# Layer norm of a prefix: its small steps moved to GpSimd and done per tile, its first loads halved

### What is the reference?

```python
xn = _layernorm(x)                               # (x - mean) / sqrt(var + 1e-5), x is (2, 8192, 1024)
Q, K, V = heads(xn @ Wq + bq), heads(xn @ Wk + bk), heads(xn @ Wv + bv)
scores = einsum('bhsd,bhtd->bhst', Q, K) / 8
mask = where(s - t >= 0, 0.99 ** (s - t), 0)
retained = einsum('bhst,bhtd->bhsd', scores * mask, V)
s = (_layernorm(retained) * gamma + beta) * sigmoid(xn @ Wg + bg) @ Wo + bo
g = silu(gelu(xn @ w1 + b1) @ w2 + b2)
return x + s * g
```

### What does the change do?

The square root, the reciprocal and the two products go from ScalarE and VectorE to GpSimd. Per tile GpSimd does three steps of one element per partition: variance plus epsilon times a constant, that to the power of -0.5, and the bias from mean and scale. There are no groups any more: each tile has its own steps, statistics have their own columns, and VectorE does the statistics alone. ScalarE's first table is that of the sigmoid in place of that of the square root. The first eight prefix tiles are loaded one by one (512 KB each), the others in pairs as before. GpSimd issues the loads of Wv, the biases and Wk from inside its loop, behind the steps of tiles 20 and 22.

```diff
 sp_prog:
-        e.dma_start(out=xpb[0][:, 0:1024], in_=xpre[:, 0:1024]).then_inc(l_x0, 16)
-        e.dma_start(out=cS[:, :], in_=cst[:, :]).then_inc(l_cst, 16)
-        e.dma_start(out=xpb[0][:, 1024:2048], in_=xpre[:, 1024:2048]).then_inc(l_xp[0], 16)
-        for pr in range(1, NPP):
-            xpre_pair(pr)
+        for j in range(NSL):
+            e.dma_start(out=xpb[j // 2][:, 1024 * (j % 2):1024 * (j % 2) + 1024],
+                        in_=xpre[:, 1024 * j:1024 * j + 1024]).then_inc(l_xt1[j], 16)
+            if j == 0:
+                e.dma_start(out=cS[:, :], in_=cst[:, :]).then_inc(l_cst, 16)
+        for pr in range(NSL // 2, NPP):
+            e.dma_start(out=xpb[pr], in_=xpre[:, 2048 * pr:2048 * pr + 2048]
...
 pool_prog:
-        e.wait_ge(l_xp[NPP - 2], 16)
-        e.dma_start(out=W3[:, 0:8192], in_=Wv[:, :]).then_inc(l_wv, 16)
-        e.dma_start(out=HB[:, 8192:10240], in_=bkv[:, :]).then_inc(l_bkv, 16)
-        e.dma_start(out=W3[:, 8192:16384], in_=Wk[:, :]).then_inc(l_wk, 16)
+        e.wait_ge(l_cst, 16)
+        for j in range(NPT + 2):
+            e.wait_ge(d_ve, j + 1)
+            e.tensor_scalar(rs[:, j:j + 1], mvp[:, 2 * j + 1:2 * j + 2], EPS,
+                            cS[:, C_IS + j:C_IS + j + 1], ALU.add, ALU.mult).then_inc(g_nw, 1)
+            e.wait_ge(g_nw, 2 * j + 1)
+            e.tensor_tensor(scA[:, j:j + 1], rs[:, j:j + 1], cS[:, C_MH:C_MH + 1],
+                            ALU.pow).then_inc(g_nw, 1)
+            e.wait_ge(g_nw, 2 * j + 2)
+            e.tensor_scalar(biA[:, j:j + 1], mvp[:, 2 * j:2 * j + 1], -1.0, scA[:, j:j + 1],
+                            ALU.mult, ALU.mult).then_inc(g_xs, 1)
+            if j == NPT - 4:
+                e.wait_ge(l_xp[-2], 16)
+                e.dma_start(out=W3[:, 0:8192], in_=Wv[:, :]).then_inc(l_wv, 16)
+            if j == NPT - 2:
+                e.dma_start(out=HB[:, 8192:10240], in_=bkv[:, :]).then_inc(l_bkv, 16)
+                e.dma_start(out=W3[:, 8192:16384], in_=Wk[:, :]).then_inc(l_wk, 16)
...
 dve_prog:
-        for b in range(len(BN)):
...
+        for j in range(NPT + 2):
...
+            step(v.bn_stats(bnst[:, 12 * k:12 * k + 6], src[:, 0:512]))
+            step(v.bn_stats(bnst[:, 12 * k + 6:12 * k + 12], src[:, 512:1024]))
+            after_step()
+            v.bn_aggr(mvp[:, 2 * j:2 * j + 2], bnst[:, 12 * k:12 * k + 12]).then_inc(d_ve, 1)
...
 act_prog:
-        a.activation(warm[:, :], warm[:, :], AF.Sqrt)
-        for b in range(len(BN)):
...
+        a.activation(warm[:, :], warm[:, :], AF.Sigmoid)
+        for j in range(NPT):
+            a.wait_ge(g_xs, j + 1)
+            a.activation(XH(j, 0, 1024),
+                         xpb[j // 2][:, 1024 * (j % 2):1024 * (j % 2) + 1024],
+                         AF.Identity, bias=biA[:, j:j + 1], scale=scA[:, j:j + 1]
+                         ).then_inc(a_xh, 1)
```

More of the change, by code:

```diff
@@ L20 @@
 NPP = NPT // 2
+NSL = 8
 DM = 1024
@@ L30 @@
 NGF = 4
-C_SQ, C_SUM, C_KD, C_EPS, C_BQ, C_BK, C_B1, C_E, C_TRI, C_ID = 0, 26, 27, 28, 29, 37, 45, 77, 78, 206
-NCC = C_ID + 64
+C_SQ, C_SUM, C_KD, C_EPS, C_BQ, C_BK, C_B1, C_MH, C_TRI, C_ID = 0, 26, 27, 28, 29, 37, 45, 77, 78, 206
+C_IS = C_ID + 64
+NCC = C_IS + NPT + 2
 def build_nc():
@@ L82, in build_nc @@
     mv = SB("mv", [128, 20], F32)
+    mvp = SB("mvp", [128, 2 * NPT + 4], F32)
+    rs = SB("rs", [128, NPT + 2], F32)
     scA = SB("scA", [128, NPT + NC], F32)
@@ L185, in build_nc @@
     l_b2 = SEM("b2_in")
-    l_xp = [SEM("xpre%d_in" % k) for k in range(NPP)]
-    l_x0 = SEM("xpre_first_in")
+    l_xt1 = [SEM("xpre_tile%d_in" % k) for k in range(NSL)]
+    l_xp = [SEM("xpre_pair%d_in" % k) for k in range(NSL // 2, NPP)]
     l_xs = [SEM("xseg0_in"), SEM("xseg1_in")]
@@ L210, in build_nc @@
     d_ch = SEM("dve_chain")
-    d_nw = SEM("scale_step")
     d_ve = SEM("variances")
-    d_xs = SEM("prefix_stats")
     d_ln = SEM("xseg_stats")
@@ L223, in build_nc @@
     d_z, d_u, d_w, d_o = SEM("z_evicted"), SEM("u_step"), SEM("w_step"), SEM("out_ready")
-    a_rs = SEM("root_ready")
     a_xh = SEM("prefix_tiles")
@@ L231, in build_nc @@
     a_h, a_th = SEM("gelu_ready"), SEM("tanh_ready")
+    g_nw = SEM("scale_step")
+    g_xs = SEM("prefix_scales")
     g_ms, g_mb = SEM("zeroed"), SEM("mb_ready")
@@ L237, in sp_prog @@
     def sp_prog(e):
-        def xpre_pair(pr):
-            e.dma_start(out=xpb[pr], in_=xpre[:, 2048 * pr:2048 * pr + 2048]
-                        ).then_inc(l_xp[pr], 16)
-        e.dma_start(out=xpb[0][:, 0:1024], in_=xpre[:, 0:1024]).then_inc(l_x0, 16)
-        e.dma_start(out=cS[:, :], in_=cst[:, :]).then_inc(l_cst, 16)
-        e.dma_start(out=xpb[0][:, 1024:2048], in_=xpre[:, 1024:2048]).then_inc(l_xp[0], 16)
-        for pr in range(1, NPP):
-            xpre_pair(pr)
+        for j in range(NSL):
[4 more added lines that the diff above has]
+        for pr in range(NSL // 2, NPP):
+            e.dma_start(out=xpb[pr], in_=xpre[:, 2048 * pr:2048 * pr + 2048]
+                        ).then_inc(l_xp[pr - NSL // 2], 16)
         def x_chunk(c):
@@ L352, in pool_prog @@
                 e.tensor_tensor(sstg[o % 2], sstg[o % 2], boS, ALU.add).then_inc(g_s, 1)
-    BN = [1, 1, 2, 2, 3, 3, 4, 4, 4, 2]
-    B0 = [sum(BN[:b]) for b in range(len(BN))]
     def dve_prog(v):
@@ L375, in bn @@
             step(v.bn_aggr(mv[:, 2 * k:2 * k + 2], bnst[:, 12 * k:12 * k + 12]))
[L377 to L381, removed]
         def rsqrt(cs):
@@ L400, in rsqrt @@
             after_step()
[L402 to L417, removed]
@@ L421, in dve_prog @@
-        v.memset(warm[:, :], 1.0).then_inc(d_wm, 1)
-        for b in range(len(BN)):
[L423 to L454, removed]
@@ new lines, in dve_prog @@
+        v.memset(warm[:, :], 1.0).then_inc(d_wm, 1)
+        for j in range(NPT + 2):
+            k = j % 4
+            if j >= NPT:
+                v.wait_ge(l_xs[j - NPT], 16)
+                src = xg[j - NPT]
+            else:
+                if j < NSL:
+                    v.wait_ge(l_xt1[j], 16)
+                elif j % 2 == 0:
+                    v.wait_ge(l_xp[(j - NSL) // 2], 16)
+                src = xpb[j // 2][:, 1024 * (j % 2):1024 * (j % 2) + 1024]
+            step(v.bn_stats(bnst[:, 12 * k:12 * k + 6], src[:, 0:512]))
+            step(v.bn_stats(bnst[:, 12 * k + 6:12 * k + 12], src[:, 512:1024]))
+            after_step()
+            v.bn_aggr(mvp[:, 2 * j:2 * j + 2], bnst[:, 12 * k:12 * k + 12]).then_inc(d_ve, 1)
+            if j == 0:
@@ L455, in dve_prog @@
                 v.wait_ge(l_cst, 16)
                 v.tensor_copy(cB[:, :], cS[:, C_SQ:C_SQ + NPT]).then_inc(d_cb, 1)
-            if b == 0 or b == len(BN) - 1:
-                for n in range(1, 4):
-                    scale_step(b, n)
         v.wait_ge(p_m, 1)
@@ L649, in xnorm @@
             if c < 2:
-                a.wait_ge(d_xs, NPT + 2)
+                a.wait_ge(g_xs, NPT + 2)
             else:
@@ L1228, in core_inputs @@
         colT(inputs["L0_attn_bk"], NDM), colT(inputs["L0_ffn_b1"], NDH),
-        np.full((128, 1), EPS, f32), tri, ident], axis=1)
+        np.full((128, 1), -0.5, f32), tri, ident,
+        (1.0 / np.where(c > 0.0, c, 1.0)).reshape(NPT, 128).T.astype(f32),
+        np.ones((128, 2), f32)], axis=1)
     m = dict(shared if shared is not None else shared_inputs(inputs))
```

### Where does the old version spend its time?

One profiled execution on the slowest core, in us unless ns is written; L12 is line 12 of the kernel. 1 busy time (PEld: TensorE's weight loads), 2 busy tenths in 40 slices (PEclk: granted clock), 3 DMA queues, 4 the chain that ended last, 5 costly groups with the idle time before them and its releaser, 6 DMA issues.

```text
span 895.1 us, 16028 instructions; the slowest of 8 cores (893.5 to 895.1 us)
## 1 busy us (share of the span) xinstructions
PE 869.7 (97%) x5980; PEld 466.7 (52%) x5980; DVE 399.3 (45%) x769; ACT 320.8 (36%) x513; POOL 129.2 (14%) x79
## 2 busy tenths in 40 slices
PE   4999999999999999999999999999999999999996
PEld 1565566666666666666544444444444444444443
DVE  4943457777777777776510144001440014300243
ACT  3651045555554454444543201331113310133100
POOL 0011022333333333433320000000000000000000
PEclk9999999999999999999999999999999999999999
DMA  8999995666666565444589255100541014410143
GB/s 274 336 175 180 216 187 85 107 101 105 101 105 114 99 114 98 71 73 72 165 282 301 66 117 118 36 1 23 115 110 36 1 33 109 112 29 1 36 109 93
DMA packets 24556, 100.80 MB, mean 113 GB/s; under 512 B 2720, under 2 KB 2848, under 8 KB 19872
## 3 DMA queue, kind: packets, MB, share of 16 engines
q1 hardware_dynamic: 21168, 69.88, 28.0%
q0 software_dynamic: 3312, 29.89, 23.4%
HBM read 110.76 MB, written 31.46 MB: 159 GB/s over the span
## 4 chain that ended last, share of the span: by engine, by line
PE 95%; DMA 2%; DVE 1%; issue 1%; ACT 1%; SPq 0%; DVEq 0%; ACTq 0%
PE ring L825 58%; PE psc L825 17%; PE pR L825 16%; DMA AB<-xpre 2%; PE ring L1010 1%; PE ring L895 1%; PE ring L967 1%; ACT W L741 0%; DVE bnst L436 0%; ACT AB L669 0%; DVE bnst L440 0%; ACT AB L683 0%; ACT AB L682 0%; ACT xnT L660 0%; DVE EB L574 0%
## 5 line engine op out<-in xcount | busy, mean ns | idle before, releaser
L825 PE MATMUL ring<-xnT,W 128*128 128x128 bf16 (+1 forms) x1792 | 228.6, 288 | 0.0
L825 PEld LDWEIGHTS ring<-xnT,W 128*128 128x128 bf16 x1792 | 133.5, 98 | 90.8 <-issue 0.4
L722 ACT ACTIVATE HB<-ring,cS 128x512 bf16<-128x512 f32 x128 | 88.0, 687 | 128.1 <-PE ring L825 128.1
L636 DVE TENSOR_TENSOR EB<-psc,EB 128x512 f32<-128x512 f32 x16 | 11.1, 692 | 265.6 <-PE psc L825 265.6
L825 PE MATMUL ring<-W,xnT 128*128 128x512 bf16 x512 | 118.5, 379 | 1.9 <-ACT AB L683 1.1
L820 ACT ACTIVATE EB<-EB 128x512 f32<-128x512 f32 x32 | 20.1, 629 | 204.3 <-DVE EB L636 204.3
L825 PEld LDWEIGHTS ring<-W,xnT 128*128 128x128 bf16 x512 | 49.2, 98 | 58.6 <-issue 2.9
L669 ACT ACTIVATE AB<-ring,cS 128x128 bf16<-128x128 f32 x128 | 36.6, 368 | 78.1 <-PE ring L825 78.1
L825 PE MATMUL ring<-WGO,xnT 128*128 128x512 bf16 x256 | 60.5, 379 | 0.0
L825 PE MATMUL psc<-WGO,HB 128*128 128x512 bf16 x256 | 57.9, 379 | 0.0
L825 PE MATMUL psc<-AB,HB 128*128 128x512 bf16 x256 | 57.9, 379 | 0.0
(11 more groups left out here) (154 smaller groups left out, 1030.7 us busy)
## 6 DMA issues: line engine op xcount, KB each, us to landing
HB<-xseg SPq DMA_DIRECT2D x16, 512.0 KB, 6.2
w2b<-w POOLq DMA_DIRECT2D x8, 1024.0 KB, 12.1
EB<-xseg SPq DMA_DIRECT2D x32, 256.0 KB, 4.6
EB<-s_scr SPq DMA_DIRECT2D x32, 256.0 KB, 5.2
out<-EB SPq DMA_DIRECT2D x32, 256.0 KB, 3.2
w1b<-w POOLq DMA_DIRECT2D x6, 1024.0 KB, 12.1
W<-w1b SPq DMA_DIRECT2D x1, 6144.0 KB, 24.2
AB<-xpre SPq DMA_DIRECT2D x4, 1024.0 KB, 17.5
```

Of the source, the lines that this page charges most:

```text
L636: v.tensor_tensor(z, bank[4 + q % 4], b2S[:, c0:c0 + 512], ALU.add).then_inc(d_z, 1)
L722: a.activation(HB[:, 512 * lt:512 * lt + 512], ring[hslot(k)][:, :], AF.Gelu, bias=cS[:, C_B1 + lt:C_B1 + lt + 1]).then_inc(a_h, 1)
L825: return t.matmul(o, l, r, start=start, stop=stop, skip_group_check=True)
```

### How fast was the old version?

| what | value |
|---|---|
| time, median of 3 runs | 896.13 us |
| the profiled execution: its time, its span | 896.6 us, 895.1 us |
| TensorE busy | 869.7 us, 97% of the span |
| VectorE, ScalarE, GpSimd busy | 45%, 36%, 14% |
| TensorE in the chain that ended last | 95% |
| busy in 25 to 30 us: TensorE, VectorE, ScalarE | 4.31, 4.75, 3.05 us of 5 |
| busy in 35 to 40 us: TensorE, VectorE, ScalarE | 5.00, 4.73, 2.73 us of 5 |
| share and rate of the DMA engines, 10 to 40 us | 0.98 to 1.01; 301 to 342 GB/s |
| load of Wv: issued, time to landing | 41.60 us, 19.1 us |
| first matmul that reads Wv | 71.13 us |
| GpSimd: end of a 1,024-wide cast, start of the memset that waits for it | 63.80, 63.92 us |

### Faster or slower?

About level: a run takes 0.32% less time than it did.

The kernel takes 893.97 us (median of 8 runs) against 896.32 us before (8 runs); the ratio is 0.9968, with a 95% interval of 0.9957 to 0.998. One of the eight, at 1,019.5 us, had the cores of one die at a granted clock of 0.86 to 0.89; such slow executions are left out of every ratio here.

The account below looks back on a forecast made before the run. Only the stretch before TensorE runs continuously could give time: tile 2 from 16.5 us plus 22 tiles of 1.88 us end near 58, 5 us before 63.04, less half a microsecond: 891.6 us, range 889.0 to 894.8.

Parts of the forecast that it names:

- The change takes two delays off: Early prefix tiles: no waiting for the rest of a pair or group, nor for scales in ScalarE's and VectorE's queues.
- The forecast's sum: Prefix on TensorE: tile 2 starts near 16.5 us, 22 tiles of 1.88 us end near 58, 5 us before 63.04.
- Tile 1 ready near 13.5 us, tile 2 near 16.5: Prefix start: tile 1 ready as tile 0 ends; tile 2 ready near 15.5, starting near 16.5 if TensorE is slow.
- The half microsecond held back for an uneven feed: Prefix: half a microsecond taken off the 5 us gain because tiles may not arrive quite evenly.
- Behind the prefix nothing should take it back: After the prefix: the gain stays; Wv lands at 60.7 us, needed near 66, and later loads have more slack.
- The way to the other side: Prefix: long power step, GpSimd 2.2 us a tile, 23 tiles end near 66, kernel 899 us; slower by over 0.2%: 0.12.

### Why was the prediction right, and what was mis-sized?

It was forecast that the kernel would be faster by about 4.5 us, at 891.6 us. It is faster by 2.4 us, at 893.97 us against 896.32 (ratio 0.9968, 0.9957 to 0.998): the direction and the place were right, the size was about half.

**The main cause.** The steps that make a tile's scale left ScalarE and VectorE for GpSimd, which before had stood idle for 40.9 us ahead of its first load. With that part of the change alone, and the loads as before, the kernel takes 894.13 us and the ratio is 0.9965 (0.9953 to 0.9977): the whole gain. Ending the groups is not enough for it. With the steps made tile by tile but on the old engines, in the old order, the kernel takes 913.08 us (ratio 1.0175): ScalarE's root waits for the scaling of the tile before, that waits for VectorE's bias, that stands behind the next tile's statistics, and a round takes 2.74 us against the 1.88 us that TensorE needs for a tile. Of the 2.74 us, 1.14 are the scaling that the root stands behind, and 1.60 go from the root to the next scaling. At tile 0 of the kernel before, with no statistics between, root to scaling took 1.19 us (to the scaling at 7.95):

```profile
6.76 0.29 ACT L733 ACTIVATE vE<-mv,cS 128x1 f32<-128x1 f32 x1 [4.00 <-DVE mv L445]
```

So the statistics add only 0.4 us; without them the round would still take some 2.3 us, an estimate from these rows (1.14 + 1.19). The groups of before had spread that round over up to four tiles, at the price of a late first tile in each group: TensorE stood 0.37, 0.37 and 0.69 us ahead of tiles 2, 4 and 6. On GpSimd the three steps take 1.4 us in a queue of their own, and on the slowest core all gaps behind tile 1 are gone. Groups on GpSimd were not tried, nor another order of the steps on the two old engines: that moving the steps brought the gain is shown, that only a move could bring it is not.

The Trainium skill, in "TensorE: Matmul & The Clock Gate", section "Architectural detail: the array is 16× 32×32, not 1× 128×128", says that ScalarE and VectorE work their queues strictly first in, first out. The traces agree: before, tile 1's aggregate began at 11.23 us, and its reciprocal came at 13.98, behind statistics of tile 2 that had begun only when tile 2 landed, at 13.37:

```profile
11.23 0.21 DVE L445 BATCH_NORM_AGGREGATE mv<-bnst 128x2 f32<-128x12 f32 x1
...
13.98 0.15 DVE L409 RECIPROCAL nY<-vE 128x1 f32<-128x1 f32 x1
```

**"The change takes two delays off": only one of them counted.** The two were a tile's wait for the rest of its pair or group, and the wait of its scale in the queues of ScalarE and VectorE; the halved loads were to serve the first. With the loads halved and the scales made as before the kernel takes 897.54 us against 896.98 (ratio 1.0009, 0.9995 to 1.0023): no gain. The reason is that the group's wait stays. TensorE gets through the early tiles sooner and stands longer at tile 6 (1.88 us on one core), and after such a gap its granted clock read 0.64 for the next 4.8 us. Cores whose clock held did gain a microsecond (893.4 us on average against 894.4), but on a third of all cores the mean clock read lower and they took 895.4, and the slowest of eight counts. The forecast's sum did not need the halved loads: tile 1 was loaded by itself before too.

**"Tile 1 ready near 13.5 us, tile 2 near 16.5": this is the term that was mis-sized.** The size of GpSimd's steps was right (estimated 1.0 to 1.5 us; 0.27, 0.55 and 0.27 us with the hand-overs, 1.42 in all). But on the core that sets the time tile 1 landed at 10.41 us and not near 9 (it had landed at 9.84 on the slowest core of before), and from its aggregate to its scaling went 1.89 us, where the old path had taken 1.54, so that it started at 15.07. And TensorE was slow not through part of tile 1 but through all of it and half of tile 2, so that tile 2 started at 18.55 and tile 3 at 21.34. From 16.5 to 18.55 are 2.05 us, and tile 2 took 0.91 us longer than the steady 1.88: together the 2.96 us between the 57.9 us that the sum gave for the last block and the 60.86 us measured. By cause, 1.57 of them are tile 1's late start and 1.39 the slow matmuls of tiles 1 and 2 beyond what was allowed for (3.48 us against 3.0, and 2.79 against 1.88). The half microsecond held back for an uneven feed was too little.

Where the slowness is the clock's, it can be tested. With spare matmuls ahead of tile 0 and between tiles 0 and 1, tiles 1 and 2 run at full speed on every core, and the ratio to the kernel before is 0.9953 (0.9941 to 0.9964): about 1 us more than the change gains (892.92 us against 893.97), where 2 to 2.5 had been expected. The intervals of the two ratios overlap, but all six of these executions, 892.40 to 893.48 us, are shorter than every one that counts of the kernel with the steps alone moved, 893.74 to 894.48, run beside them. On the latest core the spare matmuls themselves held tile 1 back, so this is not the clock's full price. So the slow clock is part of the shortfall; the late arrival of the first tiles, which differs from core to core, is the rest.

**One core was followed, and the slowest of eight counts.** The prediction took the slowest core of before and reckoned its path on. Before, seven of the eight cores waited at tile 6 for a group's scale, and the last blocks started within 1.1 us of each other, though tile 0 had started over a range of 2.8 us (9.30 to 12.11). Without that wait each core goes by when its first tiles landed and when its clock rose, and they spread over 3.7 us, 57.21 to 60.86. The middle of them (58.9) came within a microsecond of the 58 that was reckoned, which is partly luck, since the sum had been worked out for the slowest; the time goes by the last.

**"Behind the prefix nothing should take it back"**, the forecast that what the prefix gains reaches the end of the kernel, held: 2.18 us at the last diagonal block of the slowest cores, 2.34 at the last group of matmuls. It left out a load of the core's own rows. Its second chunk came among the weights before (at 52.5 to 56.2 us), VectorE stands in order behind it, and the evictions of the prefix sums, which now come sooner, stand behind that. The change happens to issue the weights 3 to 7 us later. Issued early again, the kernel takes 894.27 us against 897.16 (ratio 0.9962, 0.9947 to 0.9976), within noise of the change, but one core of the profiled execution got its chunk at 60.07 us and TensorE stood for 2.57 us. The later issue without the rest brought nothing that can be measured (ratio 0.9988, 0.9974 to 1.0003).

**The way to the other side**, a power step so long that GpSimd needs 2.2 us a tile, did not come: 1.50 us from one tile's first step to the next, when the tiles are there.

### What carries over to other kernels?

Small steps that stand in the queues of two busy engines cost by what they wait behind and not by how long they take: a chain of 1.5 us made a round of 2.74 us when the last tile's scaling stood ahead of it (1.14 us) and the next tile's statistics inside it (0.4 us), and on an idle engine the same chain, though longer by 0.4 us, cost nothing per tile. Here the start-up was decided by the last of the early waits; taking away an earlier one (a load, or tile 1's own wait) only made a later one longer. When a wait that all cores share goes, look at the spread of the cores before adding up the gain: the slowest one counts.

### What did the runs show of the hardware?

A gap of some 2 us in TensorE's work, in the middle of a full-speed stretch, was enough on some cores for the clock to fall. With the loads halved alone, one core stood for 1.88 us before tile 6 and then had a granted clock of 0.64 over 27.2 to 32 us; two others stood for 2.09 and 2.25 us, and their next four wide matmuls took 1.01 and 1.62 us in place of 0.97. On the other five cores the gap there was at most 1.65 us and the next four took 0.97. The Trainium skill, in "TensorE: Matmul & The Clock Gate", Part 1, states that how many matmuls run slowly at a start differs from run to run of the same kernel; no kernel here was traced twice to show that, but a trace shows the like from core to core: on the eight cores of one execution of the changed kernel the first four matmuls of tile 1 took from 0.97 to 1.81 us.

The column of the granted clock can miss a slow stretch. On core 0 of before, and then on core 6 of after (start and end of the stretch, its length, then busy time by engine, granted clock, DMA):

```profile
16.50:20.20 3.70, 3.34 (x19) 1.54 (x19) 3.07 (x10) 1.61 (x3) 0.00 (x0) 0.61 1.01 348
```

```profile
15.00:18.50 3.50, 3.43 (x19) 1.68 (x20) 3.19 (x9) 2.48 (x2) 2.19 (x7) 1.00 0.97 356
```

Four matmuls of 512 and 448 columns took 1.76 us in the stretch of before, and the column reads 0.61 for it. They took as long in the stretch of after, where it reads 1.00; from 21.34 us on they took 0.97. The durations are what to go by.

A power of one element per partition took 0.55 us on GpSimd, twice as long as an add and multiply (0.27), and a dependent step began 0.14 to 0.18 us after the end of the one before it (0.51 once).

A load's landing was not told by its place in the queue: the loads of the core's first two chunks were issued from 13 to 17 us on, and VectorE began on the second anywhere from 48.5 to 63.6 us (the run with groups of one tile, where VectorE itself came later, aside). Where the weights were issued near 45 us it was there by 51 us on every core, in the kernel before too; where they were issued near 42 us VectorE waited for it on most cores. How the DMA engines share between the two queues was not looked into.
